# Value products of an attention batch in four runs of four instead of two of eight, with the turn and product of the former values one tile sooner

### What is the reference?

```python
h = jnp.maximum(_layernorm(x, axis=-1), 0.0)
x = x + _L0_gnn_ref(h, adj, ...)          # 8 Euler steps of a graph ODE
h = jnp.maximum(_layernorm(x, axis=-1), 0.0)
x = x + _L1_gnn_ref(h, L1_gnn_W, adj)

def _L1_gnn_ref(h, W, adj):
    ...
    mask = jnp.where(adj == 0, -jnp.inf, 0.0)
    scores = jnp.einsum('bhid,bhjd->bhij', q, k) / np.sqrt(HEAD_DIM) + mask
    attn = jax.nn.softmax(scores, axis=-1)
    out = jnp.einsum('bhij,bhjd->bhid', attn, v)
    return out.transpose(0, 2, 1, 3).reshape(Bn, Nn, OUT_DIM)
```

### Which lines change?

The value products are spread in another way over the tiles of the next batch: four matmuls (the four heads of one block `j`) at each of tiles 6, 9, 12 and 14, where it was eight at 8 and at 14. The turn of the former values is issued at tile 2 (it was 3) and the product with the reciprocals at tile 4 (it was 5).

```diff
-    PV_AT = {8: 8, 14: 8}
+    PV_AT = {6: 4, 9: 4, 12: 4, 14: 4}
     OCOPY_AT, RECIP_AT = 15, 14
-    OT_AT, FIN_AT = 3, 5
+    OT_AT, FIN_AT = 2, 4
```

### What did one profiled run look like?

The page is one execution under the profiler, slowest core; times in us unless marked ns, Lnnn a source line. Parts: engine busy times, 40 slices in busy tenths (PEclk is TensorE's granted clock), DMA queues, the critical chain, the costliest instruction groups (busy, mean ns, idle before and its releaser), DMA issues.

```text
span 631.4 us, 13733 instructions
## 1 busy us (share of the span) xinstructions
PE 613.5 (97%) x3755; PEld 478.1 (76%) x3755; DVE 449.8 (71%) x1295; ACT 404.7 (64%) x875; POOL 304.3 (48%) x362
## 2 busy tenths in 40 slices
PE   8999999999999999999999988999999999999997
PEld 6688997899878899788897766666666666666664
DVE  6766463555546456453343689999999999999995
ACT  6344232522546235453123589999999999999995
POOL 5331344022520134400223600688888888888885
PEclk9999999999999999999999998999999999999999
DMA  3010110310444012351107899988888888888822
GB/s 121 18 50 18 53 32 1 117 34 35 150 155 158 19 53 85 135 175 37 34 18 255 169 326 379 198 189 194 187 190 188 188 188 188 189 191 187 191 68 68
DMA packets 48805, 82.59 MB, mean 131 GB/s; under 512 B 5120, under 2 KB 13952, under 8 KB 48640
## 3 DMA queue, kind: packets, MB, share of 16 engines
q1 hardware_dynamic: 48336, 82.07, 48.9%
q10 hardware_dynamic: 432, 0.07, 0.1%
HBM read 52.76 MB, written 29.36 MB: 130 GB/s over the span
## 4 chain that ended last, share of the span: by engine, by line
PE 86%; issue 5%; ACT 4%; DVE 3%; DVEq 1%; DMA 1%; ACTq 0%
PE ps_s L1733 11%; PE ps_t L89 9%; PE ps_o L1839 8%; PE ps_v L108 6%; PE ps_v L110 6%; PE ps_v L109 6%; PE ps_u L108 5%; PE ps_u L110 5%; PE ps_u L109 5%; PE ps_z L1300 5%; PE ps_z L1305 4%; PE ps_z L1301 4%; PE ps_p L567 3%; ACT v L1697 2%; PE ps_k L89 1%
## 5 line engine op out<-in xcount | busy, mean ns | idle before, releaser
L1697 ACT ACTIVATE v<-v,low 128x512 f32<-128x512 f32 x256 | 178.3, 732 | 2.3 <-DVE low L1719 2.3
L1719 DVE CUSTOM_DVE_ANT_0 v<-ps_s,pL 128x512 f32<-128x512 f32 x256 | 166.2, 682 | 6.0 <-PE ps_s L1733 5.0
L89 PEld LDWEIGHTS ps_t<-ident,v_raw 128*128 128x128 f32 x1024 | 111.8, 141 | 30.2 <-DVE p_t L1747 8.5
L1733 PE MATMUL ps_s<-pL,pH 128*128 128x512 f32 x256 | 122.9, 481 | 4.4 <-DVE low L1719 1.1
L89 PE MATMUL ps_t<-ident,v_raw 128*128 128x128 f32 x1024 | 120.9, 242 | 4.1 <-DVE p_t L1747 1.6
L1646 POOL TENSOR_TENSOR fold<-v 128x512 f32<-128x512 f32 x60 | 77.4, 1291 | 57.8 <-ACT v L1697 55.7
L950 POOL TENSOR_TENSOR v_l<-v,v_h 128x512 fp32r<-128x512 f32 x16 | 20.8, 1297 | 154.7 <-ACT v_h L1089 154.7
L1747 DVE COPY p_t<-ps_t 128x512 f32<-128x512 f32 x120 | 82.4, 687 | 1.7 <-PE ps_t L89 1.7
L1682 ACT ACTIVATE p_t<-ps_t 128x512 f32<-128x512 f32 x136 | 81.4, 599 | 1.4 <-PE ps_t L89 1.3
L1733 PEld LDWEIGHTS ps_s<-pL,pH 128*128 128x128 f32 x256 | 47.9, 187 | 37.0 <-DVE low L1719 22.9
L1133 DVE TENSOR_TENSOR ut<-ps_u,ut 128x512 fp32r<-128x512 f32 x44 | 30.4, 690 | 51.4 <-ACT ut L982 51.4
(11 more groups left out here) (269 smaller groups left out, 1200.6 us busy)
## 6 DMA issues: line engine op xcount, KB each, us to landing
pH<-qk_dram SPq DMA_DIRECT2D x64, 256.0 KB, 6.9
pL<-qk_dram SPq DMA_DIRECT2D x64, 256.0 KB, 7.7
qk_dram<-qk SPq DMA_DIRECT2D x12, 512.0 KB, 3.4
x_ln<-in_x SPq DMA_DIRECT2D x16, 256.0 KB, 2.8
x_res<-in_x SPq DMA_DIRECT2D x16, 256.0 KB, 2.6
x_dram<-v SPq DMA_DIRECT2D x16, 256.0 KB, 3.1
v_sb<-v_dram SPq DMA_DIRECT2D x16, 256.0 KB, 9.3
x<-x_dram SPq DMA_DIRECT2D x16, 256.0 KB, 2.9
```

The source lines that it names most:

```text
L89: return pe.transpose(out.bitcast(F32R), raw, ident[:, :])
L1697: act.activation(s_ring[:, n % RING, :], s_ring[:, n % RING, :], ACT.Exp, bias=low[:, n:n + 1], scale=-1.0, accum_out=total).then_inc(p_do ...
L1719: dve.tensor_tensor_reduce(s_ring[:, n % RING, :], ps_s[S_BANK[n]][:, :], mask[:, n // HEADS, :], -SCALE, 3.0e38, ALU.add, ALU.min, low[:, ...
L1733: pe.matmul(ps_s[S_BANK[n]][:, :], q_st[par][:, h, it * 128:(it + 1) * 128], k_st[par][:, h, :], start=True, stop=True).then_inc(s_mm, 1)
```

### How long did it take before?

| | us |
|---|---|
| median of 3 runs | 634.69 (633.23 to 635.31) |
| the profiled execution | 633.37, span 631.4 |
| TensorE busy | 613.5 (97%) |
| VectorE busy | 449.8 (71%) |
| ScalarE busy | 404.7 (64%) |
| GpSimd busy | 304.3 (48%) |

### Did it help?

New time over old: 1.0413, so slower.

The changed kernel takes 659.93 us (median of 5 runs, 659.38 to 660.64); the kernel before, run beside it, takes 633.66 us. The ratio is 1.0413, with a 95% interval of 1.0400 to 1.0426. That is 26.3 us, or 1.75 us for each of the 15 batches whose value products were moved (those of the last batch are made in a tail that the change leaves alone).

What follows compares the result with a forecast made beforehand. VectorE and ScalarE were taken as the limit, fed by TensorE, so only idle time both feel can be won. 634.7 less 1.9 plus 0.6 gave 633.4 us, range 630.0 to 638.0.

Steps and rivals of the forecast that it cites:

- VectorE and ScalarE are the limit, and only idle time that both feel can be won: Attention loop: the two take turns being busy; removing ScalarE's 0.27 us dry spell in some 7 pairs wins 1.9 us.
- A new stall of about 0.3 us at tile 7 in every batch: The tile 6 run, after the last copy, holds TensorE until about 427.2; tile 7's score ends 427.7, wanted at 427.38.
- The new stall falls where ScalarE has some slack: Tile 7's stall falls behind the place where ScalarE runs dry; a third of the gain counted as lost, 0.6 us.
- The shorter run at tile 14 removes the stall behind it: VectorE's one stall of a pair of batches, 0.62 us at 404.69, behind the run at tile 14, goes.
- Moving the turn of the former values one tile sooner costs nothing by itself: The turn, moved one tile sooner, adds no time: it ended before its reader by over 2 us.
- The way to the other side: Tile 7's 0.3 us stall reaches ScalarE whole in 15 batches, tile 14's stays: 639 us; chance of slower 0.25.

### Why was the prediction wrong?

The forecast was 633.4 us (630 to 638), slightly faster. The time is 659.9 us, against 633.7 for the kernel before. The direction, the size and the range missed.

**The main cause.** The first value run was put at tile 6, where TensorE must stand for the last copy of the former batch, 1.20 to 1.40 us in every batch, and then makes the run before it makes the score of tile 7. VectorE has only two maxima to do after its copy and stands 0.74 to 0.95 us in every batch but the first, where it stands 1.69. With that run at tile 7 and all else as in the change, the kernel took 645.4 us (12.2 over the kernel before, where the change is 26.3 over it): 14.1 us, over half of the loss. The other parts, by kernels that differ in one step: moving VectorE's product one tile sooner with the turn, the two runs of eight kept, 5.3 us (639.3); splitting the second run of eight into 12 and 14, 4.1 us more (643.4); splitting the first into 7 and 9, some 2.8 us more. 5.3 + 4.1 + 2.8 + 14.1 is 26.3. The parts hold for this order of steps; with the first run of eight split into 6 and 9 ahead of the second one, the two splits took about 15.5 and 5.4 us.

**VectorE and ScalarE are the limit, and only idle time that both feel can be won.** The first half is right: before the change each was busy 15.0 to 15.4 us in a batch of 15.3 to 15.4, but for VectorE in every other batch, at 14.8. The prediction took from it a gain of 1.9 us, which never came, so no run tests that figure. What it left out is that the same fact makes any late score cost in full, as there was next to nowhere to make up a stall. The pair of batches grew by 3.55 us, the whole of VectorE's new stalls.

**A new stall of about 0.3 us at tile 7 in every batch, since the run at tile 6 waits for VectorE's last copy.** This is the term that failed most: the mechanism was right, the size was not. The sum was, from the copy's start, 0.6 us to its end, nothing until the run starts, 1.0 for the run and 0.5 for the score: 2.1 us, against the 1.8 that VectorE can bridge with the copy and two maxima. The trace has 0.92 us from the copy's start (428.84) to the run's start (429.76), 1.00 to the score's start (430.76) and 0.72 until VectorE starts on it (431.48): 2.64 us, which is 0.83 more than the 1.81: the stall of 0.75 that the profile shows and 0.08 for the accumulator. The busy time of a score's row, 0.50 us, is not the time until its reader can start. In 9 of the 15 batches the run stood for ScalarE's last copy instead, which the sum left out, and in most of these the stall was 0.1 to 0.2 us longer still.

**The new stall falls where ScalarE has some slack, so that it takes only a third of the gain.** Wrong. It presumed that a gain was there. ScalarE's exponential stood 17.6 us for VectorE in the changed kernel, against 2.3 before, in several places of each batch; the stalls were passed on.

**The shorter run at tile 14 removes the stall behind it.** Wrong. The stall of 0.56 us in every other batch became 0.40 at tile 13 in every batch and 0.29 at tile 15 in every other. The run at 14 got shorter, but another was put at 12, and from the start of the run at 9 to the score behind the run at 14 TensorE worked without a pause (433.30 to 439.52, 6.2 us) while VectorE had nine operations and the small reciprocal in that stretch, about 5.6 us. With the second run of eight split and the first kept, the kernel took 643.4 us, 4.1 more than with both kept.

**The run at tile 9 was not looked at.** It stands behind a turned tile that waits for VectorE's copy in the slot of tile 8 (0.40 us). From that copy's end VectorE has a maximum, a copy and a maximum, 1.8 us, and TensorE needs 2.2 until the next score is read: a stall of 0.42 us in every batch, in a few up to 0.49.

**Moving the turn of the former values one tile sooner costs nothing by itself.** True of the turn: with it alone at tile 2 the kernel took 633.5 us against 634.1, no difference. Not true of VectorE's product, which was moved with it and which the sum put at nothing: 639.3 us against 634.0. I had checked that its input was there in time and not what its removal from behind the maximum of tile 5 does. It was 0.6 us of work for VectorE while TensorE was away on the run of eight; without it VectorE stood 0.34 us at tile 9. My first reason for it, that the product passes the last copy, was tried and fell: with that copy moved ahead again the kernel still took 638.7 us. With the run at tile 6 the same move is worth having, since that run has to wait for the product too: with the turn and the product put back to tiles 3 and 5 the changed kernel took 674.6 us. By VectorE's stalls some 6 of the 15.5 us between the profiled executions of these two kernels are the longer wait, and some 9.6 a lower clock of TensorE that came with it. The kernel makes the run wait because it writes the bank that the product still has to read. The Trainium skill's page "PSUM — Partial Sum Buffer" (PSUM bank collisions raise a hardware error) adds that TensorE may not write a bank in the cycle in which VectorE reads it. The trace agrees as far as it can: the run waited 1.72 us there with the product as its releaser. No run took this wait away.

**The way to the other side** was named: the stall at tile 7 passed on to ScalarE whole and the one behind tile 14 staying. The first half is what happened; the second stall moved and grew. At 639 us it was far too small, for the sizes above and for the run at tile 9 and the product, which it left out.

### What carries over to other kernels?

When an in-order engine feeds others that are never idle, price a block of its side work by the lead it has where the block stands: add up the reader's work between the event that lets the feeder go on and the next result it wants, and compare it with the feeder's path from that event, counted from start to start and to the reader's start. A large block that begins with three scores ahead, as the run of eight at tile 8 does, can be cheaper than a small one that first waits for a copy. And an operation of the reader's own can be the cushion that covers the block, so moving it early is not free even when its inputs are there.

### What did the runs show of the hardware?

- A run of four value products costs more than half a run of eight: 0.99 to 1.00 us from its start to that of the next score in the changed kernel, against 1.85 in the kernel before, so by estimate each run has about 0.14 us of its own, some 0.3 us a batch for four runs instead of two.
- A VectorE that waits starts on a score 0.72 to 0.74 us after the score's matmul starts (430.76 and 431.48 in the changed kernel), although the matmul's row shows 0.50 us.
- TensorE's clock can fall inside a kernel that keeps it nearly always at work. With the turn and product put back and the four runs kept, the granted clock was 0.52 during a run at tile 6, and the run took 1.91 us instead of 1.06. Of the 14 runs at tile 6 that had waited 1.71 to 1.73 us, four were slowed (1.78 to 1.94 us) and ten were not; the one in the first batch was slowed too (1.93 us, clock 0.50) after a wait of 1.35. After waits of 1.20 to 1.40 us in the changed kernel no run took over 1.07. The Trainium skill's page "TensorE: Matmul & The Clock Gate" (What's actually happening) has two levels, 1.2 and 2.4 GHz, chosen by how busy TensorE has lately been; 0.52 is close to the lower. The trace agrees in that TensorE was busy 0.53 of the 2.20 us before the slowed run, but it was busy 0.52 of the 2.20 us before one that kept its clock, so what decided between the two stays open. Such a drop makes a wait cost twice: the stall behind it was 2.41 us instead of 1.26.
